# Loading the first four experts' weights during the attention stage of a perceiver block, and splitting them ahead of the gathered rows

### What does this kernel compute?

```python
x = x + _L0_xattn_ref(_layernorm(x), ctx_1024, ...)      # stage 1: 16 sequences, 2048 context rows each
x = x + _L0_attn_ref(_layernorm(x), Wq, Wk, Wv)          # stage 2: 16 heads, 16 x 128 tokens of 512
x = x + _L0_ffn_ref(_layernorm(x), Wg, W1, W2, W3, ...)  # routing in stage 2, experts in stage 3

def _L0_ffn_ref(x, Wg, W1, W2, W3, Ws1, Ws2, Ws3):
    scores = softmax(xf @ Wg)                    # 2048 tokens, 32 experts
    weights, indices = top_k(scores, 4)
    ...
    for e in range(E):
        tok, w = ...                             # the tokens of expert e, at most 1024
        y = y.at[tok].add(swiglu(xf[tok], W1[e], W2[e], W3[e]) * w[:, None])
    z = swiglu(xf, Ws1, Ws2, Ws3)                # the shared expert, in stage 2
    return y + z
```

### What was edited?

The buffer w_raw is now allocated ahead of stage 2 and given back at once, so that it and the first buffers of stage 2 have the same place: w_raw is 48 KB per partition, and wqk_hi, wqk_lo, wv_hi and wv_lo are 16 + 16 + 8 + 8 KB. In the last group of stage 2, once the four products with wv are done, SyncE issues the four loads. In stage 3 they are no longer issued, and ScalarE and VectorE take the splits of w13 of expert 0, w2 of expert 0 and w13 of expert 1 before the splits of the first three gathered blocks, where they alternated with them.

```diff
@@ self_attention_and_routing, SyncE
             def step(g, more):
+                if not more:
+                    sp.wait_ge(v_done.sem, v_done.value(g, G))
+                    for v in range(RING):
+                        sp.dma_start(w_raw[:, v, :], W_expert[v]).then_inc(weights_landed[v], 16)
                 for j in range(G):
@@ experts
-        w_raw = m.sb("w_raw", [P, RING, W13 + W2])
+        m.sb("place_of_w_raw", [P, RING, W13 + W2])
...
-        weights_landed = [m.sem(f"weights_landed{s}") for s in range(RING)]
@@ experts, SyncE
             sp.dma_start(before[:], before_in).then_inc(const_landed, 16)
-            for v in range(RING):
-                sp.dma_start(w_raw[:, v, :], W_expert[v]).then_inc(weights_landed[v], 16)
@@ experts, ScalarE
             grant(act, up_done, y_done)
+            w13_high(0, 0, 16, None)
+            w2_high(0, 0, None)
+            w13_high(1, 1, 16, None)
             x_high(0, 0)
-            w13_high(0, 0, 16, None)
             x_high(1, 1)
-            w2_high(0, 0, None)
             x_high(2, 2)
-            w13_high(1, 1, 16, None)
             gate_of(0, 0)
@@ experts, VectorE
             grant(dve, xT_lo_done, h_steps, hT_lo_done)
+            w13_low(0, 0)
+            w2_low(0, 0)
+            w13_low(1, 1)
             x_low(0, 0)
-            w13_low(0, 0)
             x_low(1, 1)
-            w2_low(0, 0)
             x_low(2, 2)
-            w13_low(1, 1)
             inner(0, 0)
@@ build
+        with nc.sbuf_tensor("w_raw", [P, RING, W13 + W2], F32) as w_raw:
+            pass
+        weights_landed = [stack.enter_context(nc.semaphore(f"weights_landed{s}")) for s in range(RING)]
```

More of the change, by code:

```diff
@@ L784 @@
 NG = B // G
+HE = 256
+KH = HE // P
+W13 = KD * 2 * HE
+W2 = KH * D
 TOKENS = B * P
@@ L806, in self_attention_and_routing @@
 def self_attention_and_routing(nc, x1_in, W_qkT, W_vT, W_g, W_s13, W_s2, ident_in, before_in, normed_out, acc_out,
-                               pair_of_slot, expert_count):
+                               pair_of_slot, expert_count, W_expert, w_raw, weights_landed):
     CQ = 2 * D // P
@@ L1580, in _, with experts @@
             step(NG - 1, False)
-HE = 256
-KH = HE // P
-def experts(nc, normed, pair_of_slot, W_expert, expert_count, ident_in, before_in, out):
+def experts(nc, normed, pair_of_slot, W_expert, w_raw, weights_landed, expert_count, ident_in, before_in, out):
     TABLE = (TURNS + 1) * ROWS
     OVER = FAR_EACH // P
-    W13 = KD * 2 * HE
-    W2 = KH * D
     AHEAD = 6
@@ L2082, in build @@
         expert_count = stack.enter_context(nc.sbuf_tensor("expert_count", [P, E], F32))
-        self_attention_and_routing(nc, x1, W_qkT, W_vT, W_g, W_s13, W_s2, ident, before, normed, out, pair_of_slot, expert_count)
-        experts(nc, normed, pair_of_slot, W_expert, expert_count, ident, before, out)
+        with nc.sbuf_tensor("w_raw", [P, RING, W13 + W2], F32) as w_raw:
+            pass
+        weights_landed = [stack.enter_context(nc.semaphore(f"weights_landed{s}")) for s in range(RING)]
+        self_attention_and_routing(nc, x1, W_qkT, W_vT, W_g, W_s13, W_s2, ident, before, normed, out, pair_of_slot, expert_count,
+                                   W_expert, w_raw, weights_landed)
+        experts(nc, normed, pair_of_slot, W_expert, w_raw, weights_landed, expert_count, ident, before, out)
 def kernel(x, ctx_1024, L0_xattn_w_cq, L0_xattn_b_cq, L0_xattn_w_c, L0_xattn_b_c, L0_xattn_w_q, L0_xattn_b_q,
```

### What did one profiled run look like?

The page is one execution under the profiler, slowest core; times in us unless marked ns, Lnnn a source line. Parts: engine busy times, 40 slices in busy tenths (PEclk is TensorE's granted clock), DMA queues, the critical chain, the costliest instruction groups (busy, mean ns, idle before and its releaser), DMA issues. The chain is left out here.

```text
span 1774.4 us, 25544 instructions
## 1 busy us (share of the span) xinstructions
PE 1553.0 (88%) x7228; PEld 1240.6 (70%) x7228; DVE 1150.6 (65%) x1731; ACT 933.9 (53%) x1462; POOL 526.7 (30%) x454
## 2 busy tenths in 40 slices
PE   4899999999999994979988987997859999999765
PEld 3677777777777773766776776776748787777544
DVE  5788888788778854654374284455347777676655
ACT  5676776777777742531351252243126666666544
POOL 0111221111122102110510420241326666666443
PEclk8899999999999996968978987996979999999887
DMA  7776666766666635010000001000069999999876
GB/s 244 247 233 227 210 228 224 244 233 228 225 225 208 228 115 203 4 48 7 19 12 35 25 6 42 24 1 25 13 242 265 252 271 263 265 263 246 253 225 205
DMA packets 83335, 289.80 MB, mean 163 GB/s; under 512 B 14833, under 2 KB 15858, under 8 KB 76114
## 3 DMA queue, kind: packets, MB, share of 16 engines
q1 hardware_dynamic: 63282, 246.67, 40.5%
q0 software_dynamic: 20000, 42.55, 11.4%
HBM read 254.77 MB, written 34.41 MB: 163 GB/s over the span
## 5 line engine op out<-in xcount | busy, mean ns | idle before, releaser
L506 DVE TENSOR_TENSOR xa_ctx_lo<-xa_raw,xa_ctx_hi 128x1024 fp32r<-128x1024 f32 x256 | 338.7, 1349 | 59.5 <-ACT xa_ctx_hi L358 58.8
L358 ACT ACTIVATE xa_ctx_hi<-xa_raw 128x1024 fp32r<-128x1024 f32 x256 | 265.8, 1059 | 137.8 <-DMA xa_raw<-ctx_cols 62.2
L1923 DVE TENSOR_TENSOR ex_w_lo<-ex_w_raw,ex_w_hi 128x1024 fp32r<-128x1024 f32 (+1 forms) x96 | 169.8, 1771 | 83.3 <-ACT ex_w_hi L1794 82.0
L81 PE MATMUL ex_up<-ex_w_hi,ex_xT_hi 128*128 128x512 f32 x320 | 140.2, 438 | 40.0 <-DVE ex_w_lo L1923 37.5
L1743 POOL DMA_INDIRECT out<-ex_y,ex_near_pair x64 | 138.7, 2167 | 110.9 <-ACT ex_y L1828 52.1
L1794 ACT ACTIVATE ex_w_hi<-ex_w_raw 128x1024 fp32r<-128x1024 f32 (+1 forms) x96 | 143.2, 1496 | 43.7 <-DMA ex_w_raw<-W_expert 43.6
L308 POOL TENSOR_TENSOR xa_var_eps<-xa_mean_var,xa_eps_pow 128x1 f32<-128x1 f32 x16 | 3.0, 189 | 469.9 <-DVE xa_mean_var L525 469.9
L83 PE MATMUL ex_up<-ex_w_hi,ex_xT_lo 128*128 128x512 f32 x320 | 132.1, 413 | 0.0
L82 PE MATMUL ex_up<-ex_w_lo,ex_xT_hi 128*128 128x512 f32 x320 | 131.9, 412 | 0.0
L81 PE MATMUL xa_scores<-xa_ctx_hi,xa_cw_hi 128*128 128x512 f32 x256 | 103.2, 403 | 6.8 <-DVE xa_cw_lo L506 6.8
L81 PE MATMUL xa_summed<-xa_ctx_hi,xa_probsT_hi 128*128 128x512 f32 x256 | 106.9, 417 | 0.3
(11 more groups left out here) (268 smaller groups left out, 4033.9 us busy)
## 6 DMA issues: line engine op xcount, KB each, us to landing
ex_w_raw<-W_expert SPq DMA_DIRECT2D x50, 1536.0 KB, 9.2
xa_raw<-ctx_cols SPq DMA_DIRECT2D x128, 512.0 KB, 4.6
xa_raw<-ctx_rows SPq DMA_DIRECT2D x128, 512.0 KB, 4.6
out<-sa_acc SPq DMA_DIRECT2D x18, 256.0 KB, 2.0
xa_x_in<-x SPq DMA_DIRECT2D x16, 256.0 KB, 5.4
xa_raw<-W_lT SPq DMA_DIRECT2D x8, 512.0 KB, 4.6
x_rows<-xa_x SPq DMA_DIRECT2D x16, 256.0 KB, 5.1
normed_rows<-sa_xn SPq DMA_DIRECT2D x16, 256.0 KB, 2.0
```

Source lines behind the costliest of these rows:

```text
L81: nc.tensor.matmul(out, sh, mh, start=first, stop=False)
L358: return nc.scalar.activation(out, src, ACT.Copy)
L506: return V.tensor_tensor(out, raw, hi.bitcast(F32), ALU.subtract)
L1923: return V.tensor_tensor(out, raw, hi.bitcast(F32), ALU.subtract)
```

### How long did it take before?

| | |
|---|---|
| profiled execution, its own time | 1776.24 us |
| span of its trace | 1774.4 us |
| mean granted TensorE clock | 0.919 |
| PE busy | 1553.0 us, 88% |
| DVE busy | 1150.6 us, 65% |
| ACT busy | 933.9 us, 53% |
| POOL busy | 526.7 us, 30% |
| DMA moved | 289.80 MB, mean 163 GB/s |
| one load of an expert's weights | 1536.0 KB, median 9.2 us from issue to landing |

### Did it help?

About level: a run takes 0.38% less time than it did.

The changed kernel takes 1768.69 us (median of 20 runs, 1757.58 to 1779.76), the kernel before in the same comparison 1775.35 us (20 runs, 1767.09 to 1781.56). The ratio is 0.9962 with a 95% interval of 0.9945 to 0.9978, that is 6.7 us less, between 3.9 and 9.8.

A forecast was written before the change was run, and what follows sets the result against it. TensorE was taken to bound the later third stage, VectorE its start once the loads leave. Gains of 3 and 2.79 us, together 5.8, with perhaps 1 from the clock, took 1770.9 to 1764.5 us, range 1758 to 1771.

The forecast's parts named there:

- The first product comes earlier: Start of the third stage: the first product can begin at about 1306.0 us instead of 1308.99, 3 us earlier.
- the next limit: Start of the third stage: VectorE, table until 1299.28 us, then weights and first block, about 6.6 us with gaps.
- The wait ahead of the first transpose of h: Third stage, between first product and gate's product: TensorE's wait of 2.79 us goes.
- The clock dips less: Start of the third stage: perhaps 1 us from a clock that dips less.
- The gathers run alone: Start of the third stage: the weight loads leave this stretch; TensorE's first transpose had stood 4.42 us for the gathered rows.
- Time won at the start is kept to the end: Later third stage: TensorE bounds it, 99.36 of 100 us busy, so time won at its start should be kept.
- The fear: Second stage, last group: stores held up for the whole transfer, 24 us, giving about 1788 us; chance of slower 0.06.

### Why was the prediction right?

The forecast was 1764.5 us from a median of 1770.9, a gain of 5.8 to 7 us; measured were 6.7 us (3.9 to 9.8). The time itself, 1768.69 us, is 4.2 us above the forecast, because the 1770.9 came from three runs that lay low: over 20 runs the kernel before takes 1775.35 us. Counted up to the start of the first W2 result's scaling (first y), the third stage's start became 7.9 us shorter, and this is the main cause of the measured outcome. The larger part of it comes from the new order of the splits, not from the early loads: with the order alone the kernel took 0.9959 of the time (0.9944 to 0.9974), with the early loads alone 0.9991 (0.9967 to 1.0015). That the forecast gain and the measured one agree so closely is partly luck, as the sum at first y was 7.9 us and the interval is 6 us wide. The 7.9 us have three terms.

**The first product comes earlier: forecast 3 us, measured 3.5.** The prediction named VectorE as the next limit once the loads are gone, with table, weight splits and first block in a row. In the trace after the change the first product waits for VectorE's split of the first block and begins 13.5 us into the stage instead of 17.0. (The three splits took 5.62 us in a row, where the forecast counted 5.80.) With the early loads and the order of before it begins at 13.2 us, with the new order and the loads in the third stage at 17.7 us, so this term belongs to the loads, not to the order.

**The wait ahead of the first transpose of h, the gated product that goes on to W2, goes: forecast 2.8 us, measured 2.8.** This belongs to the order. With early loads and the old order the wait is still there, 2.80 us; with one split moved, the second expert's w13 ahead of the third block, it is gone. The prediction saw that the split stood between the product and the gate on VectorE. It didn't say why it was so late. The third block is transposed after the first product in TensorE's stream, so what stands behind that block on VectorE waits for the product too: 5.13 us of idle VectorE with the weights in place.

**The clock dips less: forecast perhaps 1 us, measured 1.7.** Both kernels run their first products at a granted clock of 0.50 for some 5 us. The kernel before drops once more, after TensorE stood 2.79 us ahead of the transpose of h: from there to first y pass 7.0 us at 0.76, in the changed kernel 5.3 us at 1.00. This is the term that was mis-sized. It too comes with the order: with the new order alone it is 5.3 us at 1.00, with the early loads alone, where TensorE still stands 2.80 us, 6.9 us at 0.75. So the early loads alone give 3.5 us at first y, and the new order alone 4.2 us, although it makes the first product 0.7 us later. The sum, 7.7, is close to the 7.9 of both.

**The gathers run alone.** The prediction put this first, and it is true of the trace: the rows are transposed 7.1 us into the stage instead of 11.1. But in the new order it is not what brings the time. With two of the four loads put back beside the gathers, the rows came at 10.8 us, and first y was only 0.5 us later than in the changed kernel; against the kernel before the time was 0.9946 (0.9928 to 0.9963). In the order of before it would count: there VectorE's first wait was 5.51 us for the rows, and with the early loads alone both rows and first product come 3.8 us earlier.

**Time won at the start is kept to the end.** The prediction argued this from TensorE being busy 99 of 100 us later on. That row ends at 1500 us; in the last stretch of the kernel before TensorE is busy 38.88 of 74 us:

```profile
1700.00:1774.00 74.00, 38.88 (x153) 30.00 (x151) 34.23 (x40) 30.44 (x40) 27.30 (x16) 0.77 0.71 217
```

So the row alone doesn't show it, but a delay does. With the first loads issued twice first y came 17.0 us later and the end 15.5 us (10.5 to 20.3), so most or all of it is kept. Runs of one kernel spread over some 20 us, though, and a term of 3.5 us can't be seen at the end by itself: the early loads alone gave 0.9991 (0.9967 to 1.0015), the new order alone 0.9959 (0.9944 to 0.9974), as much as the whole change. That the loads' 3.5 us reach the end is inferred from the large delay, not shown. The new order alone gained 7.3 us at the end (4.6 to 10.0) and 4.2 us at first y; whether the rest is scatter is open.

**The loads cost the second stage nothing.** The fear was that the stores of normalised rows would stand behind 6.3 MB, for as long as 24 us. The slowest load landed in 17.2 us, and the stores were not held up: from the last group's first store of rows to its first store of sums pass 83.39 us, against 83.46 before. The kernel before with such loads added in its second stage ran in 0.9988 (0.9974 to 1.0002) of the time.

### What carries over to other kernels?

Read a stage's start in each engine's own order: work whose data are there is worth nothing if it is queued behind a step that waits for another engine, and here moving one split ahead of such a step brought the first result 4.6 us forward, the early loading of 6.3 MB 3.5 us. Where runs scatter more than the effect, compare milestones counted from the stage's start, and test once with a large delay whether a shift there reaches the end. Put early loads where the transfer engines idle, and check that the next store behind them has slack.

### What did the runs show of the hardware?

GpSimd took longer to issue some gathers while VectorE split weights out of two SBUF operands. Of the first eight gathers of the third stage each takes 0.94 to 0.99 us in the kernel before, where no weight split runs beside them; in the changed kernel the two that run beside the splits take 2.63 and 3.03 us. The fifth and sixth gather in the timeline of the kernel before, then the same two in the changed one:

```profile
1299.69 0.94 POOL L1740 DMA_INDIRECT ex_xg<-normed_rows,ex_near_pair  x1 [0.30 <-issue]
1300.93 0.94 POOL L1740 DMA_INDIRECT ex_xg<-normed_rows,ex_near_pair  x1 [0.30 <-issue]
```

```profile
1300.75 2.63 POOL L1742 DMA_INDIRECT ex_xg<-normed_rows,ex_near_pair  x1 [0.30 <-issue]
1303.68 3.03 POOL L1742 DMA_INDIRECT ex_xg<-normed_rows,ex_near_pair  x1 [0.30 <-issue]
```

The Trainium skill, "SBUF — State Buffer", section "SBUF: two separate sides", says that VectorE with two SBUF inputs and a GpSimd instruction that reads SBUF lock each other out of a shared port pair. These two gathers agree with it. Not every issue beside a split is longer: further on in the kernel before, the gather at 1387.87 us took 1.01 us with a split running beside it for 0.98 us. The two are gathers of later blocks, and nothing waited for them.

Equal shares of busy DMA engines are not equal rates. With plain loads and a few gathers in flight, 1304 to 1312 us of the trace before, they moved 423 GB/s at a share of 1.01; in the steady part of the third stage, with the adds into the output, 265 GB/s at a share of 0.97.

Eight traces of kernels alike up to the last group of the second stage begin the third stage between 1292.0 and 1299.4 us. They are as far apart already at the third group's last stores, 1134.6 to 1142.2 us, so what moves them lies earlier; it was not tried.
